# Audio tower: token stage unrolled, a sum moved to GpSimd, and 26 unread TensorE products

## The diff under test

The loop is unrolled into one list of steps for each engine. The second square of ScalarE goes: since (x + 1.3)^2 = (x - 0.7)^2 + 4 (x + 0.3), the interpolation gets a row of ones and a weight row of 0.3 so that its product is x + 0.3, GpSimd adds (x - 0.7)^2 and the exponential, and VectorE adds four times the product to that sum. The products get three banks of each kind in place of two. The part over all blocks runs in four quarters in place of two halves, with the set-up work at other places between its steps, and GpSimd makes the mirrored copy of each quarter's result. All loads are issued at once. TensorE makes 20 products after its last work of the token stage, into banks that nobody reads any more, and six more at the start of the inputs' stage, ahead of the first transpose. Some unused semaphores go. The diff, cut to its core:

```diff
+TOK_PE = "I0 I1 I2 D0 I3 D1 I4 D2 I5 D3 I6 D4 I7 D5 D6 set-up D7".split()
+TOK_ACT = ("K0 K1 K2 P0 K3 P1 K4 P2 K5 P3 K6 P4 K7 P5 sines P6 P7 S0 S1 S2 S3 T0 T1 hops T2 T3 A0 X0 A1 X1 A2 X2 A3 X3 "
+           "L0 L1 L2 L3").split()
+TOK_DVE = ("Q0 Q1 W0 Q2 W1 Q3 W2 Q4 W3 Q5 W4 Q6 turns reduce Q7 W5 W6 W7 M0 H0 M1 H1 M2 H2 M3 H3 U0 G0 U1 G1 "
+           "U2 G2 U3 G3 N0 centre N1 products N2 N3 F0 F1 F2 F3").split()
...
+        CHUNKS = 4
+        CW, CT = NT * NBIN // CHUNKS, NT // CHUNKS
+        mag, d, e = (sb(n, [HP, NT * NBIN], st) for n in ("mag", "d", "e"))
...
+        psI = [bank(f"psI{s}", st) for s in range(3)]
+        psD = [bank(f"psD{s}", st) for s in range(3)]
...
@@ -186,177 +205,157 @@
                 sp.dma_start(tok[:, :], tok_pack[:, :]).then_inc(tok_loaded, 16)
                 for c in range(4):
                     a, b = c * 2 * QF, (c + 1) * 2 * QF
-                    sp.dma_start(win[:, a:b], windows[:, a:b]).then_inc(win_loaded, 16)
-                    sp.wait_ge(win_loaded, 16 * (c + 1))
+                    sp.dma_start(win[:, a:b], windows[:, a:b]).then_inc(win_loaded[c], 16)
                 sp.dma_start(main[:, :], main_pack[:, :]).then_inc(main_loaded, 16)
...
+                def interpolate(u):
+                    if u % 2 == 0:
+                        pe.wait_ge(win_loaded[u // 2], 16)
+                    wait(pe, kw_ready, u - 2)
+                    nc.tensor.matmul(psI[u % 3][:, 0:QF], t("interp", 2 * TAPS + 1), win[:, u * QF:(u + 1) * QF],
+                                     start=True, stop=True).then_inc(interp_ready, 1)
+
+                def transform(u):
+                    pe.wait_ge(kw_ready, u + 1)
+                    wait(pe, parts_ready, u - 2)
+                    for half in range(2):
+                        for pair in range(2):
+                            c = pair * LP + half * HP
+                            o = (half * 2 + pair) * 128
+                            mm = nc.tensor.matmul(psD[u % 3][0:HP, o:o + 128], kw[u % 2][:, c:c + HP], t("dft"),
+                                                  start=True, stop=True)
+                    mm.then_inc(dft_ready, 1)
+
+                for name in TOK_PE:
+                    if name == "set-up":
+                        setup_work["tensor"](pe)
+                    else:
+                        {"I": interpolate, "D": transform}[name[0]](int(name[1]))
+                for n in range(20):
+                    nc.tensor.matmul(psI[n % 3][:, 0:QF], t("interp", 2 * TAPS + 1), win[:, 0:QF], start=True, stop=True)
...
+                def kernels(u):
+                    s = u % 2
+                    act.wait_ge(interp_ready, u + 1)
+                    wait(act, sum_ready, u - 1)
+                    f(sq[s][:, :], psI[u % 3][:, 0:QF], ACT.Square, bias=t("b_gauss")).then_inc(square_ready, 1)
+                    act.wait_ge(square_ready, u + 1)
+                    f(gauss[s][:, :], sq[s][:, :], ACT.Exp, scale=-0.5).then_inc(gauss_ready, 1)
+
+                def squares(u):
+                    act.wait_ge(dft_ready, u + 1)
+                    wait(act, power_ready, u - 1)
+                    f(parts2[u % 2][:, :], psD[u % 3][0:HP, :], ACT.Square).then_inc(parts_ready, 1)
...
+                stt = v.scalar_tensor_tensor
+
+                def kernels(u):
+                    s = u % 2
+                    dve.wait_ge(sum_ready, u + 1)
+                    wait(dve, dft_ready, u - 1)
+                    stt(out=kw[s][:, :], in0=psI[u % 3][:, 0:QF], scalar=4.0, in1=both[s][:, :], op0=ALU.mult,
+                        op1=ALU.add).then_inc(kw_ready, 1)
...
+                def finals(c):
                     dve.wait_ge(log_ready, c + 1)
-                    h = hid[:, c * CT * D:(c + 1) * CT * D].rearrange("p (t f) -> p t f", f=D)
-                    m, lg = view(mag, c), view(power, c)
-                    ch.settle()
-
-                    ch.tick(nc.vector.scalar_tensor_tensor(out=h[:, :, 0:NBIN], in0=m, scalar=0.5, in1=lg,
-                                                           op0=ALU.mult, op1=ALU.subtract))
-                    ch.settle()
-                    ch.tick(nc.vector.tensor_copy(h[:, :, NBIN:D], h[:, :, NBIN - 2:0:-1]))
-                ch.settle()
+                    dve.wait_ge(least_ready, c + 1)
+                    stt(out=hidden(c)[:, :, 0:NBIN], in0=view(mag, c), scalar=0.5, in1=view(power, c), op0=ALU.mult,
+                        op1=ALU.subtract).then_inc(half_ready, 1)
+
+                work = {"Q": kernels, "W": powers, "M": maxima, "H": thresholds, "U": kept, "G": gaps, "N": least,
+                        "F": finals}
+                for name in TOK_DVE:
+                    if name in setup_work:
+                        setup_work[name](dve)
+                    else:
+                        work[name[0]](int(name[1]))
+
+            @block.gpsimd
+            def _(pool):
+                for u in range(NQ):
+                    pool.wait_ge(gauss_ready, u + 1)
+                    wait(pool, kw_ready, u - 1)
+                    nc.gpsimd.tensor_tensor(both[u % 2][:, :], sq[u % 2][:, :], gauss[u % 2][:, :], ALU.add)\
+                        .then_inc(sum_ready, 1)
+                for c in range(CHUNKS):
+                    pool.wait_ge(half_ready, c + 1)
+                    wait(pool, hid_ready, c)
+                    h = hidden(c)
+                    nc.gpsimd.tensor_copy(h[:, :, NBIN:D], h[:, :, NBIN - 2:0:-1]).then_inc(hid_ready, 1)
...
         with nc.Block() as block:
             @block.tensor
             def _(pe):
+                for n in range(6):
+                    mm(ring[n % 3][:, 0:QF], w("ident"), w("keep", a=0, b=2 * LP), start=True, stop=True)
                 steps(pe, "tensor")
 
...
-        self.mu_ready, self.xc_ready, self.sq_ready, self.sum_ready, self.var_ready, self.rstd_ready, \
-            self.xn_ready = (sem(f"{name}_{n}") for n in (
-                "mu_ready", "xc_ready", "sq_ready", "sum_ready", "var_ready", "rstd_ready", "xn_ready"))
+            self.mu_ready, self.xc_ready, self.sum_ready = (sem(f"{name}_{n}") for n in ("mu_ready", "xc_ready", "sum_ready"))
+        self.sq_ready, self.var_ready, self.rstd_ready, self.xn_ready = (sem(f"{name}_{n}") for n in (
+            "sq_ready", "var_ready", "rstd_ready", "xn_ready"))
...
-    put("interp", diag(interp.astype(np.float32)))
+    put("interp", np.concatenate([diag(interp.astype(np.float32)), np.full((1, 2 * WIN), 0.3, np.float32)]))
...
-    put("b_gauss", np.full((128, 1), -0.7, np.float32))
-    put("b_poly", np.full((128, 1), 1.3, np.float32))
+    put("b_gauss", np.full((128, 1), -1.0, np.float32))
...
+    windows = np.concatenate([windows, np.ones((1, windows.shape[1]), windows.dtype)])
```

More of the change, by code:

```diff
@@ L55, in columns @@
     return out, at
-TOK_COLS, TOK_W = columns([("interp", 128), ("dft", 128), ("b_gauss", 1), ("b_poly", 1)])
+TOK_COLS, TOK_W = columns([("interp", 128), ("dft", 128), ("b_gauss", 1)])
 MAIN_COLS, MAIN_W = columns([
@@ L152, in tokens @@
         tok = sb("tok", [128, TOK_W], st)
-        win = sb("win", [2 * TAPS, NQ * QF], st)
+        win = sb("win", [2 * TAPS + 1, NQ * QF], st)
         power = sb("power", [HP, NT * NBIN], st)
[L155 to L158, removed]
+        sq, both, gauss, kw = ([sb(f"{n}{s}", [128, QF], st) for s in range(2)] for n in ("sq", "sum", "gauss", "kw"))
@@ L159, in tokens @@
         parts2 = [sb(f"parts2_{s}", [HP, 512], st) for s in range(2)]
[L160 to L164, removed]
-        mx = sb("mx", [HP, NT], st)
[L166 to L177, removed]
+        CHUNKS = 4
+        CW, CT = NT * NBIN // CHUNKS, NT // CHUNKS
@@ new lines, in tokens @@
+        mag, d, e = (sb(n, [HP, NT * NBIN], st) for n in ("mag", "d", "e"))
+        mx = sb("mx", [HP, NT], st)
+        psI = [bank(f"psI{s}", st) for s in range(3)]
+        psD = [bank(f"psD{s}", st) for s in range(3)]
+        tok_loaded = sem("tok_loaded")
+        win_loaded = [sem(f"win_loaded{c}") for c in range(4)]
+        interp_ready, square_ready, sum_ready, kw_ready, gauss_ready, dft_ready, parts_ready, power_ready = (
+            sem(n) for n in ("interp_ready", "square_ready", "sum_ready", "kw_ready", "gauss_ready", "dft_ready", "parts_ready",
+                             "power_ready"))
@@ L179, in t @@
+        mag_ready, top_ready, over_ready, mask_ready, kept_ready, gap_ready, gap_abs, exp_ready, least_ready, log_ready, \
+            half_ready, hid_ready = (sem("tok_" + n) for n in (
+                "mag_ready", "top_ready", "over_ready", "mask_ready", "kept_ready", "gap_ready", "gap_abs", "exp_ready",
+                "least_ready", "log_ready", "half_ready", "hid_ready"))
         def t(name, rows=128):
@@ L181, in t, with wait, span, view @@
             return tok[0:rows, at:at + width]
+        def wait(eng, signal, count):
+            if count > 0:
+                eng.wait_ge(signal, count)
+        def span(c):
```

(146 more changed lines are left out.)

## What the kernel has to compute

```python
interp = cubic_interpolate_1d(signal, 0.25)          # 4 points a sample
windows = interp[:, idx]                             # 249 windows of 64
def _apply_kernels(x):
    poly = (x + 1.3) ** 2
    gauss = jnp.exp(-0.5 * ((x - 0.7) / 1.0) ** 2)
    return 0.5 * poly + 0.5 * gauss
kw = _apply_kernels(windows)
M = jnp.abs(jnp.fft.fft(kw, axis=-1))
Mmax = jnp.max(M, axis=-1, keepdims=True)
mask = jax.nn.sigmoid((M - 0.12 * Mmax) * 1.0)
tokens = soft_minimum(M * mask, 0.9 * Mmax, 1.0)     # -logsumexp(-a, -b)
```

## The kernel as it stood

| | |
|---|---|
| time, median of 3 (lowest to highest) | 440.33 us (435.21 to 441.3) |
| profiled execution, its time / its span | 440.21 us / 438.4 us |
| mean granted TensorE clock | 0.874 |
| PE busy | 360.5 us (82%) |
| VectorE busy | 304.8 us (70%) |
| ScalarE busy | 273.3 us (62%) |
| GpSimd busy | 165.2 us (38%) |

### One profiled run, no edit

The page is one execution under the profiler, slowest core; times in us unless marked ns, Lnnn a source line. Parts: engine busy times, 40 slices in busy tenths (PEclk is TensorE's granted clock), DMA queues, the critical chain, the costliest instruction groups (busy, mean ns, idle before and its releaser), DMA issues. The chain is left out here.

```text
span 438.4 us, 6896 instructions
## 1 busy us (share of the span) xinstructions
PE 360.5 (82%) x2310; PEld 214.0 (49%) x2310; DVE 304.8 (70%) x614; ACT 273.3 (62%) x445; POOL 165.2 (38%) x163
## 2 busy tenths in 40 slices
PE   3993009999999842899999997599999999999992
PEld 1573005555665521677777776445444444434330
DVE  0229978999883696899999971436676566777631
ACT  3667744676565639888888931155666666566670
POOL 0000017999985440666666634303113021110100
PEclk9998557999898555599999998569999999999997
DMA  1050000000000000000000000000001010010011
GB/s 40 28 227 1 0 1 0 1 1 1 1 1 0 1 0 1 0 2 1 1 1 3 2 1 1 0 0 1 11 15 24 0 25 8 17 24 11 14 26 23
DMA packets 8521, 5.70 MB, mean 13 GB/s; under 512 B 8080, under 2 KB 8208, under 8 KB 8360
## 3 DMA queue, kind: packets, MB, share of 16 engines
q1 hardware_dynamic: 8488, 5.27, 4.2%
HBM read 3.23 MB, written 2.04 MB: 12 GB/s over the span
## 5 line engine op out<-in xcount | busy, mean ns | idle before, releaser
L1341 POOL TENSOR_TENSOR cen<-cen,main 125x8 f32<-125x8 f32 x16 | 26.9, 1682 | 57.5 <-DVE cen L1593 30.4
L950 POOL TENSOR_TENSOR turned<-ua,vb 128x250 f32<-128x250 f32 x32 | 26.1, 816 | 39.0 <-DVE vb L1088 39.0
L1621 DVE TENSOR_TENSOR zg<-sto,G 128x500 f32<-128x500 f32 x32 | 21.6, 674 | 22.5 <-PE G L1460 14.4
L1372 ACT ACTIVATE h<-A,main 128x500 f32<-128x500 f32 x56 | 35.2, 671 | 3.2 <-PE A L1412 3.2
L951 POOL TENSOR_TENSOR turned<-ua,vb 128x250 f32<-128x250 f32 x32 | 30.9, 966 | 0.0
L1420 PE MATMUL A<-h,main 128*64 128x500 f32 x128 | 30.4, 595 | 0.0
L566 PE MATMUL in<-main,xn 125*128 125x125 f32 x32 | 5.3, 290 | 28.9 <-DVE xn L680 28.9
L1386 POOL TENSOR_TENSOR key<-gw,key 125x64 f32<-125x64 f32 x8 | 2.6, 321 | 70.1 <-DVE key L1588 70.1
L729 POOL TENSOR_SCALAR rstd<-var 125x8 f32<-125x8 f32 x8 | 4.1, 513 | 64.0 <-DVE var L675 64.0
L1516 ACT ACTIVATE sto<-A,main 128x500 f32<-128x500 f32 x32 | 21.4, 673 | 8.2 <-PE A L1420 8.2
L291 DVE TENSOR_TENSOR kw<-poly,gauss 128x500 f32<-128x500 f32 x8 | 5.4, 680 | 26.9 <-PE psD L217 15.9
(11 more groups left out here) (271 smaller groups left out, 1027.1 us busy)
## 6 DMA issues: line engine op xcount, KB each, us to landing
main<-main_pack SPq DMA_DIRECT2D x1, 2434.0 KB, 9.0
tower_out<-y SPq DMA_DIRECT2D x8, 125.0 KB
tower_out<-y SPq DMA_DIRECT2D x8, 124.0 KB
win<-windows SPq DMA_DIRECT2D x4, 148.4 KB
tok<-tok_pack SPq DMA_DIRECT2D x1, 129.0 KB, 2.1
```

The lines of the kernel that those rows point to most:

```text
L950: g(x[:, 0, :], y[:, 0, :], z[:, 0, :], ALU.subtract)
L1341: nc.gpsimd.tensor_tensor(N.rstd[u % 2][:, :], N.var[u % 2][:, :], w("minus_half", HP), ALU.pow)\
L1372: x = nc.scalar.activation(dst[:, :], src, ACT.Relu, bias=bias)
L1621: v.tensor_tensor(zg[n][:, :], zr[n % 2][:, :], G[:, 0:QF], ALU.mult).then_inc(zg_done, 1)
```

## On the chip

New time over old: 1.0324, so slower.

| | before | after |
|---|---|---|
| time, median (lowest to highest) | 438.08 us (435.21 to 441.3) | 453.09 us (449.42 to 453.96) |
| ratio, 95% interval | | 1.0324 (1.0219 to 1.043): slower |
| profiled execution, time / span | 440.21 / 438.4 us | 453.96 / 452.1 us |
| VectorE's or GpSimd's last work of the token stage ends | 59.15 us | 61.51 us |
| TensorE's last work of the token stage ends | 36.9 us | 71.6 us |

A forecast was written before the change was run, and what follows sets the result against it. TensorE was taken to bound the token stage to 37.5 us (6.2 + 29.9 + 1.4), then VectorE to about 59, nothing gained; the 20 products hidden, 1 to 3 us gained on the first block: 438 us, 427 to 452.

The forecast's parts named there:

- at the upper they end before the stage does: Token stage's end: the 20 unread products take some 18 to 22 us at the upper clock level, finishing before the stage.
- the other side: Token stage: 39-row products don't hold the upper level, stage ends near 74 us, kernel about 453 us; slower given 0.22.
- Nothing gained: Token stage, unrolled: ends at about 59 us against 59.15, copies and waits saved being given back by later square roots.
- 2.5 + 18 + 1.2 us: Behind the last transform: 2.5 us ahead, VectorE's 18 us, GpSimd's last copy 1.2 us; stage ends at about 59.
- The 18 for VectorE: Behind the last transform: 24 operations of about 0.62 to 0.70 us, 16 in dependent pairs, and 2.9 us of set-up.
- the sum: TensorE's last transform in the token stage: 6.2 + 29.9 for eight blocks + 1.4 for set-up products = 37.5 us.
- the blocks would stay at the lower level nearly to the end: TensorE in the token stage's blocks: lower clock level expected nearly to the end, eight blocks needing 29.9 us.
- The six products: Ahead of the first transposes: six products fit TensorE's 6 us wait; first block's products, 5 us, run faster, gaining 1 to 3.
- GpSimd's sum and the lighter ScalarE: Token stage blocks: taking poly off ScalarE and adding a GpSimd sum (1269 ns for such a size) is hidden behind TensorE.

## Afterwards

### Why the prediction was wrong

The forecast was 438 us (427 to 452), the same as before; the kernel took 453.09 against 438.08, 3.2% slower. The main cause is the 20 unread products. They run over 39 rows at the lower level of TensorE's clock (1.2 GHz; the upper is 2.4), 1.67 us each, and take 33.7 us from 37.9 to 71.6 us, while the token stage's last wanted work ends at 61.5. All engines wait for them at the barrier, 10.1 us. With these 20 left out the kernel took 444.5 us, 8.6 us less, and the first transposes came 9.6 us earlier. So the 20 are 8.6 of the 15.0 us lost. The rest is 6.4 us, or 8.8 against the kernel before as it ran beside that run (435.7 us, the 444.5 being 2.1% above it); it goes with the rest of the change, and about half of it is the order of TensorE's products.

- **The step that failed: "at the upper they end before the stage does".** The prediction had both prices, 18 to 22 us for the 20 at the upper level and 37 at the lower, and took the upper as the likelier. It had itself noted that TensorE had been busy without a gap and yet at its lower level in the stretch where half the work is this very product; that the same product would then hold or find the upper level was not read from any row. The kernel before with the 20 alone put behind its token stage took 446.5 us against 435.7; in its traced execution (441.9 us, its shortest) the level was up when they began, and they lost it after about 5 us. The price that it gave for the other side, a stage that ends near 74 us and 453 us in all, is close to what came (71.6 and 453.1), but with too small a chance and just outside the range. That the 453 fits so well is partly luck: it counted the 20 at 1.85 us each and the unrolling at nothing; they took 1.67 each and are 8.6 of the 15.0 us.
- **"Nothing gained" from the unrolling: too kind.** It had the last transform end at 37.5 us and the stage at about 59. They ended at 37.9 and 61.5, each about 2.4 us later than before. The term that was too small is the work behind the last transform: 2.5 + 18 + 1.2 us in the forecast, 2.6 + 19.8 + 1.2 measured, 23.6 as before. The 18 for VectorE is the low end of its own terms (24 operations of 0.62 to 0.70 us and 2.9 of set-up make 17.8 to 19.7). That the last transform came when forecast is partly luck: the first product started at 4.3 us where the sum has 6.2, but one interpolation and one transform in turn take 3.96 us a block where the sum has 3.74, and the set-up products, now ahead of the last transform and at the lower level, took 2.6 us in place of 1.4. That the blocks would stay at the lower level nearly to the end was right for this order.
- **What it could not see in one profile: the kernel before often does better than that profile.** The profiled execution of 440.2 us had its level rise late. In a run with the same loop (that with the 20 put behind it) the level rose at 18.6 us, right after two transforms back to back, and the last transform ended 5.4 us earlier. Not each such pair brings the rise: in the profile before, two earlier pairs did not, and in the changed kernel the sixth and seventh transforms, back to back, did not, though the level rose behind the same two in the run without the 26. The change puts one interpolation after each transform. Done to the kernel before alone, that made it 442.5 us, 1.1% slower, with no execution below 441.35. With the pairs put back, and none of the 26, the unrolled kernel took 440.0 us, 0.9% above the kernel before; without the 26 but by ones it was 1.9%. That the short executions of the kernel before are those with an early rise fits this and is not shown: no trace is of one.
- **The rest, some 0.9%, is seen and not isolated.** In the run with the pairs put back the last transform still waits 3.1 us for VectorE, which does the phase reduction ahead of the last sum, and GpSimd's four copies end 1.2 us after VectorE.
- **The six products: as good as nothing.** 1 to 3 us were forecast as gained by them. They did raise the level (the first block's transposes took 0.59 us in place of 1.10) but held the first transposes for 0.7 us after their input was there, and by the second block's transposes the delay was down from 12.85 to 10.4 us. It was not kept: at the third block it was 12.05, and at the last transposes 13.8 (141.0 against 127.2 us); VectorE, busy 9.8 of each 10 us from 80 to 100, most likely sets the pace there. Without the six the kernel took 443.4 us, with them 444.5.
- **GpSimd's sum and the lighter ScalarE** were hidden behind TensorE in the blocks, as predicted: there the trace shows TensorE without a gap from 9.79 us on.

The Trainium skill ("TensorE: Matmul & The Clock Gate", section "What's actually happening") says that the lower level is the default and activity releases it, by how busy the engine has been of late. A reader who takes busy to mean "without gaps" would have 20 such products bring the upper level and hold it. The trace of the changed kernel does not bear that reading out: they ran 33.7 us without a gap at 1.67 us each, and the six behind them, over 128 rows, had the level up in 3.3 us.

### What to carry to other kernels

Before work is added to hold a clock, look in the trace for a stretch of that same work and take its price there; here it ran at the lower level without a gap, and so did 20 more of it. Such work ahead of a barrier must also be short at the lower price, since what nobody reads still holds everybody up. And when steps are reordered, look at which kind stands together: here each rise seen in the token stage came behind two blocks' transforms (128 rows) in a row, though not each such pair brought one.

### What the runs showed of the hardware that was not expected

- The level fell under products of 500 columns over 38 rows while TensorE had no gap, in the kernel before with the 20 added: weight loads 0.42 us apart until 35.7 us, 0.83 from 36.4 on.
- In the profiles here the granted clock reads 1.00 from the start of the span until its first fall, whatever the level is: in the changed kernel it is 1.00 from 50 to 80 us, where the spacing of the loads halves at 75. Until that fall the duration of like instructions is the better witness.
- At the lower level, one interpolation and one transform in turn took 3.96 us a block, two and two 3.67: the finer alternation costs about 0.29 us a block.
